# Pairs of batches in the adapter's down product, total and splitting, eight shared slots for y and z, and A's stack built by DMA through DRAM

**Profiler page.** One profiled execution on the slowest core, in us unless ns is written; L12 is line 12 of the kernel. 1 busy time (PEld: TensorE's weight loads), 2 busy tenths in 40 slices (PEclk: granted clock), 3 DMA queues, 4 the chain that ended last, 5 costly groups with the idle time before them and its releaser, 6 DMA issues.

```text
span 404.4 us, 14375 instructions
## 1 busy us (share of the span) xinstructions
PE 386.0 (95%) x5376; PEld 363.3 (90%) x5376; DVE 300.0 (74%) x478; ACT 163.2 (40%) x269; POOL 63.3 (16%) x150
## 2 busy tenths in 40 slices
PE   3899989999999999999999999999999999999992
PEld 3798889999999999999999999999999999999982
DVE  0977777787778777877786777778777877777785
ACT  1675333344334334433443343344334433443440
POOL 1711111111111111111111111111111111111100
PEclk9999999999999999999999999999999999999998
DMA  6984899999999999999999999999999999999837
GB/s 213 421 335 178 307 310 293 370 363 357 370 361 350 340 387 353 348 372 360 361 369 349 355 360 351 362 357 370 378 356 333 350 369 370 359 331 390 356 156 260
DMA packets 20607, 137.77 MB, mean 341 GB/s; under 512 B 2292, under 2 KB 2804, under 8 KB 4340
## 3 DMA queue, kind: packets, MB, share of 16 engines
q1 hardware_dynamic: 20596, 137.64, 94.3%
HBM read 70.52 MB, written 67.11 MB: 340 GB/s over the span
## 4 chain that ended last, share of the span: by engine, by line
PE 89%; DVE 3%; POOL 2%; DMA 2%; issue 1%; SPq 1%; ACT 0%; DVEq 0%; POOLq 0%
PE y_ps L297 55%; PE v_ps L310 15%; PE up_ps L322 15%; PE v_ps L318 4%; DMA w_first<-in_mix_w 1%; POOL spread L266 1%; DVE a_terms L521 1%; PE up_ps L351 1%; DVE a_terms L579 1%; ACT a_stack L433 0%; DVE a_sel L516 0%; DMA cond_sb<-in_condition 0%; SPq L176 0%; DVE v_rest L502 0%; POOLq L233 0%
## 5 line engine op out<-in xcount | busy, mean ns | idle before, releaser
L297 PE MATMUL y_ps<-w_sel,x_sb 128*128 128x128 f32 x2048 | 256.2, 279 | 6.4 <-POOL w_sel L241 6.3
L297 PEld LDWEIGHTS y_ps<-w_sel,x_sb 128*128 128x128 f32 x2048 | 241.6, 194 | 7.2 <-issue 7.0
L422 ACT COPY y_sb<-y_ps 128x512 f32<-128x512 f32 x256 | 150.3, 587 | 222.8 <-PE y_ps L297 222.7
L521 DVE TENSOR_TENSOR a_terms<-y_sb,up_ps 128x2048 f32<-128x2048 f32 x62 | 141.9, 2289 | 50.1 <-PE up_ps L322 50.1
L322 PEld LDWEIGHTS up_ps<-v_terms,a_sel 128*128 128x128 bf16 x1024 | 57.5, 98 | 16.3 <-issue 13.6
L322 PE MATMUL up_ps<-v_terms,a_sel 128*128 128x128 bf16 x1024 | 68.3, 220 | 3.2 <-DVE v_terms L508 2.3
L310 PE MATMUL v_ps<-y_sb,b_sel 128*16 128x128 f32 x2048 | 68.5, 274 | 1.4 <-issue 1.2
L229 POOL TENSOR_TENSOR w_sel<-w_all,ident 128x128 f32<-128x128 f32 x60 | 27.5, 458 | 208.1 <-PE y_ps L297 207.8
L310 PEld LDWEIGHTS v_ps<-y_sb,b_sel 128*16 128x16 f32 x2048 | 50.3, 96 | 9.4 <-issue 1.8
L516 DVE COPY a_sel<-a_stack 128x2048 bf16 x63 | 43.0, 683 | 0.6 <-ACT a_stack L433 0.6
L235 POOL COPY b_sel<-b_all 128x256 f32 x64 | 26.8, 419 | 102.1 <-PE v_ps L310 101.1
(11 more groups left out here) (29 smaller groups left out, 36.7 us busy)
## 6 DMA issues: line engine op xcount, KB each, us to landing
x_sb<-in_x SPq DMA_DIRECT2D x63, 1024.0 KB, 8.3
out_z<-a_terms SPq DMA_DIRECT2D x62, 1024.0 KB, 10.1
out_z<-a_terms SPq DMA_DIRECT2D x8, 256.0 KB, 3.0
a_all<-in_up_a SPq DMA_DIRECT2D x2, 512.0 KB, 7.0
b_all<-in_down_b SPq DMA_DIRECT2D x1, 1024.0 KB, 10.2
w_all<-in_mix_w SPq DMA_DIRECT2D x1, 1024.0 KB, 14.8
x_sb<-in_x SPq DMA_DIRECT2D x1, 768.0 KB, 4.2
w_first<-in_mix_w SPq DMA_DIRECT2D x4, 64.0 KB, 7.2
```

Source lines behind the costliest of these rows:

```text
L297: last = nc.tensor.matmul(y_ps[bank_of[n]][:, j * D:(j + 1) * D], x_sb[k][:, c * P:(c + 1) * P], w_sel[k % 2][:, :], start=True, stop=True)
L422: nc.scalar.copy(y_sb[k][:, g * BANK:(g + 1) * BANK], y_ps[bank_of[k * GROUPS + g]][:, :]).then_inc(y_kept, 1)
L521: nc.vector.tensor_tensor(z_sb[k], y_sb[k][:, :], up_ps[:, :], ALU.add).then_inc(z_done, 1)
```

**Old kernel.**

| | before |
|---|---|
| time, median of 3 runs | 404.77 us (404.15 to 405.3) |
| span of the profiled execution | 404.4 us |
| TensorE matmuls busy | 386.0 us (95%) |
| VectorE busy | 300.0 us (74%) |
| ScalarE busy | 163.2 us (40%) |
| GpSimd busy | 63.3 us (16%) |
| moved by DMA | 137.77 MB, 341 GB/s over the span |
| share of the 16 DMA engines taken by the main queue | 94.3% |
| TensorE's mean granted clock (1 is full) | 0.996 |

**Computes.**

```python
def _L0_cond_ref(x, condition, weights):        # x (64, 128, 2048), weights (16, 128, 128)
    W = weights[condition]
    return jnp.einsum('bct,bcd->bdt', x, W)

def _L1_cond_ref(x, A, B, adapter_ids):         # A (8, 2048, 16), B (8, 16, 2048)
    B_sel = B[adapter_ids]
    A_sel = A[adapter_ids]
    Bx = jnp.einsum('bni,bri->bnr', x, B_sel)
    out = jnp.einsum('bnr,bor->bno', Bx, A_sel)
    return out * SCALING                        # SCALING = 1.0

x = x + _L0_cond_ref(x, itok_B_0_15, L0_cond_weights)
x = x + _L1_cond_ref(x, L1_cond_A, L1_cond_B, itok_B_3_7)
return x
```

**Patch.** A pair of batches shares one run of `down` (64 matmuls), one eviction of partial sums, one `total` over 256 columns and one splitting of v; `up` and the final addition stay by batch and run one pair later. y and z share eight slots, where z is added into y's slot in place, so that ScalarE's eviction into a slot waits for the store of eight batches earlier; x keeps four slots, and `a_sel` gets four. A arrives with r on the partitions. VectorE splits it into three bf16 terms (in slots 4 to 7 of y and z), three DMAs store the terms in a scratch array in DRAM, and eight DMAs load them from there into 16 partitions of `a_stack` each. The transposes and their evictions are gone, and the first `up` stands behind the mix of the sixth batch. The last two batches are again handled one by one.

```diff
...
+    X_SLOTS = 4
+    YZ_SLOTS = 8
+    BODIES = N // YZ_SLOTS
+    PAIRS = N // 2
     Y_BANKS = 3
...
+    A_SLOTS = 4
...
-        x_sb = [sb(f"x_sb{s}", [C, T]) for s in range(SLOTS)]
-        y_sb = [sb(f"y_sb{s}", [P, CHUNKS * D]) for s in range(SLOTS)]
+        x_sb = [sb(f"x_sb{s}", [C, T]) for s in range(X_SLOTS)]
+        yz_sb = [sb(f"yz_sb{s}", [P, CHUNKS * D]) for s in range(YZ_SLOTS)]
...
+        a_all, a_rest = yz_sb[4], yz_sb[5]
+        a_terms = [yz_sb[6][:, 0:T // 2].bitcast(BF16), yz_sb[6][:, T // 2:T].bitcast(BF16),
+                   yz_sb[7][:, 0:T // 2].bitcast(BF16)]
         a_stack = sb("a_stack", [P, ADAPTERS, T], BF16)
...
+            def store_term(m):
+                sp.wait_ge(a_split, (1, 3, 4)[m])
+                sp.dma_start(a_scratch[m, :, :], a_terms[m]).then_inc(term_stored[m], 16)
+            def load_stack(m):
+                sp.wait_ge(term_stored[m], 16)
+                for j in range(TERMS):
+                    if A_TERM[j] == m + 1:
+                        sp.dma_start(a_stack[j * R:(j + 1) * R, :, :],
+                                     a_scratch[m, :, :].rearrange("(a r) t -> r a t", r=R)
+                                     ).then_inc(stack_loaded, 16)
+            def store(b, k):
                 sp.wait_ge(z_done, b + 1)
-                sp.dma_start(out[b, :, :], z_sb[slot]).then_inc(z_stored[slot], 16)
+                sp.dma_start(out[b, :, :], yz_sb[k][:, :]).then_inc(z_stored[k], 16)
...
-            load_a(0)
+            sp.dma_start(a_all[:, :], up_a).then_inc(a_loaded, 16)
             load_w(1)
-            load(1, 1)
-            load_a(1)
+            load_first(1)
+            load_w(2)
+            load_first(2)
             sp.dma_start(b_all[:, :], down_b.rearrange("p a k r -> p (a k r)")).then_inc(b_loaded, 16)
-            for b in range(2, SLOTS):
-                load_w(b)
-                load(b, b)
+            store_term(0)
+            load_w(3)
+            load_first(3)
+            load(4, 4)
+            load_stack(0)
+            store_term(1)
+            store_term(2)
             sp.dma_start(w_all[:, :], mix_w.rearrange("c s d -> c (s d)")).then_inc(w_loaded, 16)
...
+            load(5, 5)
+            load_stack(1)
+            load_stack(2)
+            load(6, 6)
+            load(7, 7)
+            def step(b, k):
+                store(b - 5, (k - 5) % YZ_SLOTS)
+                load(b + 4, (k + 4) % YZ_SLOTS)
+                store(b - 4, (k - 4) % YZ_SLOTS)
+                load(b + 5, (k + 5) % YZ_SLOTS)
+            load(8, 0)
+            load(9, 1)
+            store(0, 0)
+            store(1, 1)
...
+            for b in range(10, 16, 2):
+                step(b, b % YZ_SLOTS)
+            with sp.Fori(2, BODIES - 1) as i:
+                for k in range(0, YZ_SLOTS, 2):
+                    step(i * YZ_SLOTS + k, k)
+            step(N - 8, 0)
+            step(N - 6, 2)
+            for b in range(N - 9, WHOLE):
+                store(b, b % YZ_SLOTS)
...
+            def down(b, k, u):
+                pe.wait_ge(y_kept, GROUPS * (b + 2))
+                pe.wait_ge(b_ready, b + 2)
+                wait(pe, v_step, 3 * u - 1)
+                down_batch(k, 0)
+                down_batch(k + 1, 1).then_inc(part_made, 1)
...
+            def total(u, cols=slice(0, 2 * D)):
+                pe.wait_ge(part_kept, u + 1)
+                nc.tensor.matmul(v_cols[:, cols], spread[:, :, :].rearrange("p j r -> p (j r)"),
+                                 part_sb[:, cols], start=True, stop=True).then_inc(v_made, 1)
...
+            def up(b, k, u):
+                pe.wait_ge(v_split, u + 1)
+                pe.wait_ge(a_ready, b + 1)
                 wait(pe, z_done, b)
                 for c in range(CHUNKS):
                     last = up_chunk(k, c)
                 last.then_inc(up_made, 1)
-            def up_by_bank(b, k):
-                pe.wait_ge(v_split, b + 1)
-                pe.wait_ge(a_ready, b)
...
+            def step(b, k, u, landed):
+                before, older = (k - 2) % YZ_SLOTS, (k - 4) % YZ_SLOTS
                 mix(b, k, 0, landed)
-                down(b - 1, (k - 1) % SLOTS)
-                up(b - 2, (k - 2) % SLOTS)
+                down(b - 2, before, u - 1)
                 mix(b, k, 1)
-                total(b - 1)
+                total(u - 1)
+                up(b - 4, older, u - 2)
                 mix(b, k, 2)
                 mix(b, k, 3)
-            pe.wait_ge(built, 4)
+                mix(b + 1, k + 1, 0, landed)
+                mix(b + 1, k + 1, 1)
+                up(b - 3, older + 1, u - 2)
+                mix(b + 1, k + 1, 2)
+                mix(b + 1, k + 1, 3)
             for b in range(2):
                 for g in range(GROUPS):
                     if (b, g) == (0, EARLY // (4 * P)):
                         pe.wait_ge(x_rest_loaded, 16)
-                    mix(b, b, g, 16)
+                    mix(b, b, g, 16 if g == 0 else None)
+            mix(2, 2, 0, 16)
+            pe.wait_ge(part_cleared, 1)
+            down(0, 0, 0)
+            mix(2, 2, 1)
             pe.wait_ge(filled, FILLED)
...
             total(0)
             mix(2, 2, 2)
-            turn(4)
-            turn(5)
             mix(2, 2, 3)
...
+            for g in range(GROUPS):
+                mix(3, 3, g, 16 if g == 0 else None)
+            mix(4, 4, 0, 32)
+            down(2, 2, 1)
+            mix(4, 4, 1)
             total(1)
...
+            mix(4, 4, 2)
+            mix(4, 4, 3)
+            for g in range(GROUPS):
+                mix(5, 5, g, 32 if g == 0 else None)
+            up(0, 0, 0)
+            mix(6, 6, 0, 32)
+            down(4, 4, 2)
+            mix(6, 6, 1)
             total(2)
...
+            up(1, 1, 0)
+            mix(6, 6, 2)
+            mix(6, 6, 3)
+            mix(7, 7, 0, 32)
+            up(2, 2, 1)
+            mix(7, 7, 1)
+            mix(7, 7, 2)
+            mix(7, 7, 3)
+            up(3, 3, 1)
+            with pe.Fori(1, BODIES - 1) as i:
+                for k in range(0, YZ_SLOTS, 2):
+                    step(i * YZ_SLOTS + k, k, i * (YZ_SLOTS // 2) + k // 2,
+                         i * 32 + 16 * (k // X_SLOTS) + 16)
...
-            def keep(b, k, g):
+            def keep(b, k, g, stored=0):
                 if g == 0:
-                    wait(act, z_done, b - SLOTS + 1)
+                    wait(act, z_stored[k], stored)
                 act.wait_ge(y_made, GROUPS * b + g + 1)
-                nc.scalar.copy(y_sb[k][:, g * BANK:(g + 1) * BANK],
+                nc.scalar.copy(yz_sb[k][:, g * BANK:(g + 1) * BANK],
                                y_ps[bank_of[k * GROUPS + g]][:, :]).then_inc(y_kept, 1)
...
+            for b in range(YZ_SLOTS):
+                if b == 4:
+                    for m in range(3):
+                        act.wait_ge(term_stored[m], 16)
+                for g in range(GROUPS):
+                    keep(b, b, g)
             with act.Fori(1, BODIES) as i:
-                for k in range(SLOTS):
+                for k in range(YZ_SLOTS):
                     for g in range(GROUPS):
-                        keep(i * SLOTS + k, k, g)
...
+            def split_a():
+                nc.vector.tensor_copy(a_terms[0], a_all[:, :]).then_inc(a_split, 1)
+                dve.wait_ge(a_split, 1)
+                nc.vector.tensor_tensor(a_rest[:, :], a_all[:, :], a_terms[0], ALU.subtract).then_inc(a_split, 1)
+                dve.wait_ge(a_split, 2)
+                nc.vector.tensor_copy(a_terms[1], a_rest[:, :]).then_inc(a_split, 1)
+                dve.wait_ge(a_split, 3)
+                nc.vector.tensor_tensor(a_terms[2], a_rest[:, :], a_terms[1], ALU.subtract).then_inc(a_split, 1)
+            def keep_part(u, cols=slice(0, 2 * D)):
+                dve.wait_ge(part_made, u + 1)
+                nc.vector.tensor_copy(part_sb[:, cols], part_cols[:, cols]).then_inc(part_kept, 1)
+            def split_v(u, s, cols=slice(0, 2 * D)):
+                dve.wait_ge(v_made, u + 1)
+                nc.vector.tensor_copy(v_first[:, cols], v_cols[:, cols]).then_inc(v_step, 1)
...
+            def step(b, k, u):
+                older = (k - 4) % YZ_SLOTS
+                which, other = adapter_of(b), adapter_of(b + 1)
+                keep_part(u - 1)
+                finish(b - 4, older)
+                pick_a(which, k % A_SLOTS)
+                split_v(u - 1, (k // 2 - 1) % 4)
+                finish(b - 3, older + 1)
+                pick_a(other, (k + 1) % A_SLOTS)
...
-            for part in range(PARTS):
-                dve.wait_ge(a_loaded[part], 16)
-                split_a(part)
+            dve.wait_ge(a_loaded, 16)
+            split_a()
             dve.wait_ge(filled, FILLED)
-            stack(0)
-            stack(1)
             keep_part(0)
-            stack(2)
-            stack(3)
             split_v(0, 0)
...
             keep_part(1)
             split_v(1, 1)
-            finish(0, 0, 0)
```

(230 more changed lines are left out.)

220 lines of the change are left out of this document (45 added, 175 removed).

**Outcome.** Run time went up by 8.7%.

The changed kernel takes 440.72 us (median of four runs; 437.2 to 442.76), the kernel before 404.67 us (four runs, one more than above; 404.15 to 405.3): a ratio of 1.0875 with a 95% interval of 1.0823 to 1.0927. It is slower by 36 us, where 398 us were forecast. The profiled execution has a span of 438.4 us against 404.4.

A forecast was written before the change was run, and what follows sets the result against it. The prediction took TensorE and the DMA engines (358 GB/s) as nearly coinciding limits of the steady part. It summed 404.8 - 7.8 (transposes) - 3 (pairs) + 4 (waits) = 398 us, range 391 to 406.

The forecast's parts named there:

- the 5.8 MB for the stack: At the start: three stores and eight loads of 0.52 MB each, at 419 GB/s some 14 us of DMA.
- free DMA time: Stretch from 30 to 40 us, share 0.46, takes up 5.4 us; holding back the first stores takes up some more.
- 4 us for what TensorE would wait: At the start: charge for stack DMA time left over after the free share, +4 us.
- the round trip: At the start: A's terms stored and loaded back, with x loads queued behind, should make TensorE wait; within the 4 us.
- the credit for the pairs: Steady part: the total in half the instructions, fewer changes of work on TensorE, -3 us in all.
- The transposes' 7.8 us: At the start: the 128 transposes on TensorE go, with the evictions behind them, -7.8 us.
- The way to the other side: Transfers already the limit; 5.8 MB cost 16 us, only 5.4 given back; end near 415 us; chance of slower 0.20.

**Why the prediction was wrong.**

**The main cause.** The stack of A's terms is loaded by eight DMAs of 0.52 MB, each into 16 neighbouring partitions, and these run at about 116 GB/s (4.5 us from one landing to the next) where the loads of the kernel before, into all 128 partitions, moved 419 GB/s from 10 to 20 us. They hold the queue. `w_all`, queued behind the first three, lands late, and TensorE waits 16.8 us for the weights made from it; the last load of the stack lands at 75 us, and TensorE waits another 13.0 us for it. So the first `up` begins at 76.91 us instead of 34.19. With the same eight loads going to all 128 partitions instead of 16 the kernel took 410.79 us instead of 440.72: 30 of the 36 us, and of these two waits 2.8 us were left. With 16 partitions eight apart, the destination being all that changed, it took 424.98 us. The run with 128 partitions also reads the rows of the scratch array in sequence; with sequence alone changed, into 16 neighbouring partitions, the kernel took 434.41 us in its one execution, so that some 6 of the 30 us may belong to it, and not the bulk.

The Trainium skill, page "SBUF — State Buffer", section "Door 1: The DMA port swizzle", gives partitions 0 to 15 four of sixteen ports and 104 GB/s for 1 MiB. The traces come out near that for loads of 0.52 MB: 116 GB/s between two landings, 99 GB/s from the first of five landings to the last, and 1.7 times the rate between landings in the run with partitions eight apart, which by the page's formula reach eight ports.

**The step that failed.** The forecast priced the 5.8 MB for the stack at the rate of the loads of x, 14 us, let free DMA time take up most of it and charged 4 us for what TensorE would wait. That term measured some 30 us. 4.2 of the 5.8 MB are loads into 16 partitions; 4.2 MB at 116 GB/s are 36 us of a queue in which x, w_all and the two other terms stand behind them. The rate was taken from a transfer of another shape. The forecast did see that TensorE would have to wait for the round trip; it mis-sized the wait. The 398 us forecast would not have come out with this term right either: at the full rate the kernel takes 410.79 us, for the reasons below.

**Where the time went, by stage.** The time at which ScalarE began the last eviction of y for some batches, from the timelines, with the span's end; "full rate" is the run with 128 partitions:

| last eviction of batch | before | changed | changed minus before | full rate | full rate minus before |
|---|---|---|---|---|---|
| 7 | 65.2 | 91.6 | +26.4 | 61.5 | -3.7 |
| 9 | 76.9 | 108.1 | +31.2 | 78.5 | +1.5 |
| 61 | 380.9 | 408.5 | +27.6 | 378.8 | -2.1 |
| 63 | 392.6 | 423.2 | +30.5 | 393.5 | +0.9 |
| end of the span | 404.4 | 438.4 | +34.0 | 408.7 | +4.3 |

The changed kernel and the run with 128 partitions stand 30.1 us apart at batch 7 and 29.7 at the end. All of the loads' cost arises before batch 7 is done, and the rest is common to both.

**The size of the credit for the pairs was right.** The forecast credited 3 us to the shared products; from batch 9 to batch 61 the step per batch fell from 304.0 / 52 = 5.85 us to 300.4 / 52 = 5.78, in both kernels of the new form, 3.6 us in all. The forecast gave the totals as the reason; in this stretch they were busy 20.1 us before and 15.5 after, but `down` fell as much, from 55.5 to 50.5. The slots of y and z changed together with the pairs, and no run separates them, so what brought the 3.6 us is not shown.

**The transposes' 7.8 us.** The forecast took off the whole 7.8 us that TensorE spent on transposes. TensorE lost that work, but as far as the timelines show the time came back in neither kernel of the new form. At full rate the kernel was 3.7 us ahead at batch 7, but with three `up` done by then instead of six, and `down` for six batches instead of seven. From the start of one product to that of the next these take 0.9 and 1.0 us, so the work put off is worth some 3.7 us (an estimate from the timelines): the front gained about nothing even where the loads were not slow. In the place of the transposes its timeline shows waits for the weights of the third and the fifth batch:

```profile
22.27 2.07 PE L302 MATMUL y_ps<-w_sel,x_sb 128*128 128x128 f32 x8 [4.43 <-POOL w_sel L244]
37.49 1.81 PE L302 MATMUL y_ps<-w_sel,x_sb 128*128 128x128 f32 x8 [2.81 <-POOL w_sel L231]
```

In the stretches with these waits the mean granted clock was 0.66 (20 to 30 us) and 0.89 (30 to 40), against 1.00 in the kernel before, and the first two runs of `down` for a pair took 3.53 and 2.89 us, later ones 1.94. No run takes these apart.

**Two costs that the forecast did not have.** Between batches 7 and 9, where the straight code goes over into the loop, 5 us are lost in both kernels; 0.9 us of it is one of the `up` put off. TensorE in the changed kernel there:

```profile
98.64 1.22 PE L333 MATMUL v_ps<-part_sb,spread 128*128 128x256 f32 x2 [2.28 <-DVE part_sb L493]
99.66 1.91 PE L337 MATMUL up_ps<-v_terms,a_sel 128*128 128x128 bf16 x16
101.36 3.97 PE L302 MATMUL y_ps<-w_sel,x_sb 128*128 128x128 f32 x32
```

The total waits for VectorE's copy of the partial sums, which comes late behind a pending addition, a pick of the batch's A terms and 1.0 us in which VectorE waited for nothing that the profile shows, and after the wait the 16 matmuls of `up` take 1.91 us instead of 1.06. From 90 to 100 us the mean granted clock is 0.92: of the two levels, 1.2 and 2.4 GHz, the lower was granted for a part of the time. At the end another 6.4 us are lost (from +27.6 to +34.0). With `up` a pair later six of them, not four, and one `down` more remain after the mix of batch 61; this work put off is worth 2.8 us of the 6.4. Three `up`, not two, remain when the last mix is done, and the last two wait 1.47 and 3.89 us for an addition, where in the kernel before they waited 0.93 and 1.42 us for the splitting of v:

```profile
426.50 1.05 PE L337 MATMUL up_ps<-v_terms,a_sel 128*128 128x128 bf16 x16 [1.47 <-DVE yz_sb L517]
...
431.72 1.86 PE L337 MATMUL up_ps<-v_terms,a_sel 128*128 128x128 bf16 x16 [3.89 <-DVE yz_sb L522]
```

These two are why the kernel with full-rate loads is still 1.4% slower than before (interval 0.6% to 2.1%): -3.7 + 5.2 - 3.6 + 6.4 = +4.3 us, by the table; with the work put off counted where it was put off, 0 + 4.3 - 3.6 + 3.6. Their causes are read from the traces; no run took them away.

**The way to the other side.** The forecast did name a slower end, 415 us, by transfers that are already the limit in the steady part, so that the 5.8 MB cost 16 us at 358 GB/s. The direction was right, the mechanism was not: the steady part became no slower (358 GB/s from 150 to 200 us before and after), and what the slow loads cost had arisen before batch 7 was done, by loads at 116 GB/s.

**What to carry to other kernels.**

Price a DMA by a transfer of the same shape, the partitions that it fills included: half a megabyte into 16 neighbouring partitions cost 4.5 us of the queue, in which nearly 2 MB go into 128 at 419 GB/s. A slow transfer in a shared queue delays all that is issued behind it, so what matters is when the last piece lands that the first blocked product needs; here the end came 360 to 362.5 us after the first `up`, whatever was done to the loads. When a software pipeline is made longer, price its filling and its draining as well as its step: here 3.6 us gained in 52 steps stood against some 8 us lost at the loop's entry and at the end, besides 3.7 us of work that was only put off. Work taken off an engine brings nothing in a stretch where the engine then waits for a load: here 7.8 us of transposes went and the front gained about nothing.

**What the runs showed of the hardware.**

- The DMA engines' busy share stayed at 1.00 to 1.05 while 123 to 252 GB/s were moved, the same share as at 417 GB/s from 10 to 20 us in the same kernel. The share alone does not show a slow destination; share and GB/s together do.
- Sixteen partitions are filled at different rates according to where they lie: 123 and 142 GB/s in the slow stretch for neighbours, 208 and 260 for partitions eight apart. The first four of five loads of 0.52 MB landed 4.2 to 4.5 us apart for neighbours, 2.5 to 2.7 for partitions eight apart and 1.3 to 1.4 for all 128.
- TensorE had nothing to do from 40 to 50 us and its granted clock was 0.50 there (1.2 GHz of the two levels); in the next 10 us, with 8.91 us busy, it was 0.63 on the mean, so that the mixes that followed the wait began slowly too: the first eight matmuls took 2.08 us, eight later ones (at 95.20 us) 1.16.
